# Batch norm of a graph layer from the moments of its input, and the product one stage later

## The chip, the cores and the metric

The kernel runs on one core of a Trainium2 chip. Its engines are TensorE (PE; its loads of stationary operands are listed as PEld), VectorE (DVE), ScalarE (ACT), GpSimd (POOL) and SyncE (SP), which issues loads. The metric is the device time of one execution in microseconds (us). The median of three timed executions is given, and one further execution was profiled.

## The reference, cut to what matters

Four graph layers run one after another on 50000 nodes of 48 features with 50000 edges; each is added to its input and normalised over the features. Only the end of the fourth is touched:

```python
deg = segment_sum(ones, dst)               # with one loop per node
dinv = rsqrt(deg)
h = x @ W
agg = segment_sum(h[src] * dinv[src] * dinv[dst], dst) + b
mean = agg.mean(axis=0)                    # over all nodes
var = jnp.square(agg - mean).mean(axis=0)
y = (agg - mean) * rsqrt(var + 1e-5) * gamma + beta
x = layernorm(x + relu(y))                 # over the 48 features
```

The kernel sums the scaled inputs over the edges first and multiplies by `W` afterwards, so the matrix product acts on a table of 50000 x 48 sums, `ally`.

## The kernel before, in words

128 lanes hold 392 nodes each (50176 places, of which 50000 are nodes; the last lane has only the first 216). The nodes of a lane are treated in 14 groups of 28 (`GN`), so a group is a tile of 128 x 28 x 48 = 128 x 1344 fp32 elements. Stages follow one another, with a barrier of all engines between them; within a stage each engine runs its own list of instructions in order and waits on semaphores. `over_nodes` runs a body over the groups, in pairs, partly in a loop; `over_lagged` does so with steps that belong to earlier groups: `(1, step)` is done for the group before. The stages in order are the sort of the edges, then for each layer an edge stage and a node stage. The last edge stage leaves its sums in `ally` in SBUF. Its code is written out, not looped. Then come the three stages of this document.

`nodes3` computes per group: SP loads the group's own rows of `table3` and its degrees; POOL adds the rows to `ally` (L2240, `n_total`); ACT takes a root and DVE the reciprocal of the degrees plus one, and DVE scales by it (L2258, `n_h`). The product is made by the class `Product`, which the first node stage `nodes0` uses too: PE turns pairs of nodes by a transpose (L2019; 14 per group in chunks of 4, 4, 4, 2), ACT copies the turned chunk from PSUM to SBUF (L2056, `n_xT`), PE multiplies it by the weights (L2031), which stand twice on a diagonal, with the bias as one more row. An fp32 product is two PE instructions in the trace, a transpose is one. DVE copies the result back into `ally` (L2266).

`batch_statistics` computes mean and variance over all nodes: DVE sums `ally` over the nodes (L2315, L2317), PE sums over the lanes by a product with ones, DVE subtracts the mean in 16 chunks (L2325), ACT squares (L2343), DVE sums the squares (L2309), PE sums them (L2357), and a few small instructions give `scale3`.

`finish` scales, shifts and cuts at zero, adds the residual `x3` and normalises: POOL multiplies by `scale3` (L2390) and adds `beta3` (L2393), DVE joins with the residual (L2404), and the class `Norm` does the rest: sum (L1933, `total`), subtraction of the mean (L1935, `centred`), square on ACT (L1958), sum (L1941, `spread`), variance (L1943), root on ACT (L1964), reciprocal (L1950) and scaling (L1952, `fin_out`), which ACT's queue stores. `nodes0` has the same steps around the same product, so its rows show how `Norm` and `Product` run together. `nodes2`, the node stage before the last, takes all degrees of a lane in one tile of 392.

Of the kernel before, what the change touches and what calls it, by code (L numbers as in the profile page):

```python
# [20 lines left out]
P = 128  # L21
# [158 lines left out]
def load_constants(nc, keep, d):  # L180
# [5 lines left out]
                w3=[2 * (D + 1), 2 * D], gamma3=[P, D], beta3=[P, D], zline=[P, NZ],  # L186
                rline=[P, NR], mean=[P, D], scale3=[P, D], upper=[P, HI], lane=[P, P],
# [10 lines left out]
    with ExitStack() as ctx:  # L198
# [3 lines left out]
        for name, shape in (("embT", [NE, NZ]), ("adT", [NE, NE]), ("ejT", [NE, NZ]), ("pairs", [NZ, NZ]),  # L202
# [10 lines left out]
                 ("beta3", d["beta3"].partition_broadcast(P))]  # L213

        N_LOADS = len(loads) + 8 + 8 + 5 * NR

        @block.sync
        def _(sp):
# [1984 lines left out]
def nodes3(nc, c, d, ally):  # L2203

    with ExitStack() as ctx:
        s = Scope(nc, ctx, "n3")
        x = [s.sb(f"x{b}", [P, GN, D]) for b in range(2)]
        total = [s.sb(f"total{b}", [P, GN, D]) for b in range(2)]
        deg = [s.sb(f"deg{b}", [P, GN]) for b in range(2)]
        dm, root, dinv = (s.sb(n, [P, GN]) for n in ("dm", "root", "dinv"))  # L2210
        prod = Product(s, nc, c, "w3")
        h = prod.x
        loaded = s.sems("loaded", 2)
        summed, dm_ready, rooted, inverted, pool_passed, sp_passed = (
            s.sem(n) for n in ("summed", "dm_ready", "rooted", "inverted", "pool_passed", "sp_passed"))
        block = ctx.enter_context(nc.Block())

        def group(u, b):
            return ally[:, bass.ds((2 * u + b) * (GN * D), GN * D)].rearrange("p (t c) -> p t c", c=D)

        @block.sync
        def _(sp):
            def body(u, b, rows):
                g = 2 * u + b
                R = slice(0, rows)
                hold(sp, dm_ready, g - 1, sp_passed)
                hold(sp, summed, g - 1, sp_passed)
                sp.dma_start(x[b][R, :, :].rearrange("p t c -> p (t c)"), node_rows(d["table3"], g, rows, D)).then_inc(
                    loaded[b], 16)
                sp.dma_start(deg[b][R, :], node_rows(d["indeg"], g, rows)).then_inc(loaded[b], 16)  # L2230
            over_nodes(sp, body)

        @block.gpsimd
        def _(pool):
            def body(u, b, rows):
                g = 2 * u + b
                R = slice(0, rows)
                hold(pool, loaded[b], 32 * (u + 1), pool_passed)
                hold(pool, prod.x_ready, g - 1, pool_passed)
                nc.gpsimd.tensor_tensor(total[b][R, :, :], group(u, b), x[b][R, :, :], ALU.add).then_inc(summed, 1)  # L2240
            over_nodes(pool, body)

        @block.vector
        def _(dve):
            v = nc.vector
            prod.place_ones()

            def operands(u, b, rows):
                g = 2 * u + b
                R = slice(0, rows)  # L2250
                wait(dve, loaded[b], 32 * (u + 1))
                v.tensor_scalar_add(dm[R, :], deg[b][R, :], 1.0).then_inc(dm_ready, 1)
                wait(dve, rooted, g + 1)
                v.reciprocal(dinv[R, :], root[R, :]).then_inc(inverted, 1)
                wait(dve, inverted, g + 1)
                wait(dve, summed, g + 1)
                wait(dve, prod.turned, prod.CHUNKS * (g - 1))
                v.tensor_tensor(h[b][R, :, 0:D], total[b][R, :, :], spread(dinv[R, :], D),  # L2258
                                ALU.mult).then_inc(prod.x_ready, 1)

            def keep(u, b, rows):

                R = slice(0, rows)
                y = group(u, b)
                for tiles, product in prod.results(dve, u, b, rows):
                    v.tensor_copy(prod.by_bank(y[:, tiles, :]), product).then_inc(prod.taken, 1)  # L2266

            over_lagged(dve, [(0, operands), (1, keep)])

        @block.tensor  # L2270
        def _(pe):
            prod.tensor_program(pe)

        @block.scalar
        def _(act):
            def body(u, b, rows):
                R = slice(0, rows)
                wait(act, dm_ready, 2 * u + b + 1)
                nc.scalar.activation(root[R, :], dm[R, :], ACT.Sqrt).then_inc(rooted, 1)
                prod.copies(act, u, b, rows)  # L2280
            over_nodes(act, body)


def batch_statistics(nc, c, ally):

    FULLW = NW - (NODES - N)
    CA, CB = FULLW // 8, (NW - FULLW) // 8
# [221 lines left out]
```

## Time and profile before

| | us |
|---|---|
| median of three executions (5253.7 to 5261.01) | 5260.48 |
| the profiled execution | 5253.95 |
| its span | 5252.2 |
| `nodes3` | 152.0 |
| `batch_statistics` | 95.6 |
| `finish` | 175.6 |

Over the whole span PE is busy 57%, DVE 65%, ACT 20% and POOL 52%. The span is the time from the first to the last instruction or transfer; the rest of the execution lies outside it. In the timeline a row gives start, duration, engine, line and operation, output and input, and in brackets how long the engine had been idle and for whom. PE's clock is given as a share: 0.5 is 1.2 GHz and 1.0 is 2.4 GHz.

### The profile page before, as it was taken

What the parts mean: (1) busy time and instruction counts of PE and PEld (TensorE: products, weight loads), DVE (VectorE), ACT (ScalarE), POOL (GpSimd) and SP (SyncE); (2) the same over time, 40 slices, a digit from 0 to 9 for tenths busy, and PEclk for the clock granted to TensorE, in tenths of its full rate; (3) what the DMA queues carried; (4) which work ended last, traced back from release to release, by engine and by line L of the source; (5) the groups of instructions that cost most, each with busy time, mean ns of one, the idle gap of its engine ahead of it and who ended that gap; (6) DMA issues with size and microseconds to landing.
All of it is one profiled execution on the core that took longest, in us unless ns stands there. A gap on an engine that the chain in (4) does not pass through costs nothing. (4 is left out here: it accounts for less than half of the span.)

```text
span 5252.2 us, 60202 instructions
## 1 busy us (share of the span) xinstructions
PE 2995.6 (57%) x17781; PEld 2495.0 (48%) x17781; DVE 3431.1 (65%) x8950; ACT 1056.4 (20%) x2375; POOL 2726.9 (52%) x2445
## 2 busy tenths in 40 slices
PE   3877805541566644355554428888886636666700
PEld 2555502220466644355554425666665636666700
DVE  4787807773444448677779977777777864443489
ACT  2332201110000012000015554444441100000211
POOL 0288777776877722677730017775000047776224
PEclk9999956675555555555555557877885555555555
DMA  1110101115111152122112221111001321111113
GB/s 42 35 33 25 33 3 41 41 41 177 16 19 19 19 52 94 41 39 40 39 29 54 49 40 20 20 20 15 1 1 49 113 67 19 19 19 40 48 37 110
DMA packets 288926, 212.80 MB, mean 41 GB/s; under 512 B 212862, under 2 KB 257696, under 8 KB 288624
## 3 DMA queue, kind: packets, MB, share of 16 engines
q1 hardware_dynamic: 144784, 90.48, 7.2%
q0 software_dynamic: 75072, 50.40, 6.1%
q10 hardware_dynamic: 68768, 68.25, 3.9%
q8 instruction: 147, 2.41, 0.2%
q14 instruction: 155, 1.27, 0.1%
HBM read 129.41 MB, written 79.43 MB: 40 GB/s over the span
## 5 line engine op out<-in xcount | busy, mean ns | idle before, releaser
L1072 POOL DMA_INDIRECT last_rows<-tmp_table,keep_take x391 | 426.9, 1092 | 746.3 <-SPq L1178 627.4
L1072 POOL DMA_INDIRECT l_rows<-tmp_table,keep_take x391 | 399.7, 1022 | 564.0 <-POOLq L172 445.2
L528 POOL DMA_INDIRECT tmp_sorted<-sort_pay,sort_row x391 | 439.8, 1125 | 293.2 <-DVE sort_row L629 174.3
L1072 POOL DMA_INDIRECT l_rows<-tmp_table,l_take x391 | 432.5, 1106 | 149.4 <-issue 118.9
L1072 POOL DMA_INDIRECT gcn_rows<-tmp_table,keep_take x391 | 428.0, 1095 | 134.1 <-issue 118.9
L540 POOL DMA_INDIRECT tmp_sorted<-sort_cnt,sort_row x391 | 392.5, 1004 | 119.1 <-issue 119.1
L1093 DVE TENSOR_TENSOR l_acc<-l_acc,psum 128x49 f32 (+2 forms) x1222 | 267.7, 219 | 237.0 <-PE psum L1150 87.5
L685 DVE SCALAR_TENSOR_TENSOR sort_run<-psum,sort_early 128x392 f32<-128x392 f32 x391 | 196.8, 557 | 230.7 <-PE psum L820 230.7
L1150 PE MATMUL psum<-last_rows,last_hot_main 128*128 128x48 f32 x782 | 176.9, 413 | 225.6 <-ACTq L1084 150.1
L820 PE MATMUL psum<-sort_zw,sort_pohT 128*128 128x392 bf16 x391 | 123.3, 459 | 315.1 <-ACT sort_pohT L896 314.8
L1796 PE MATMUL psum<-l_rows,n_hot 128*128 x784 | 173.7, 414 | 203.3 <-DVE n_hot L1807 203.3
L1150 PE MATMUL psum<-gcn_rows,gcn_hot_main 128*128 128x49 f32 x782 | 176.9, 413 | 189.1 <-ACTq L1084 95.3
L1150 PEld LDWEIGHTS psum<-last_rows,last_hot_main 128*128 128x128 f32 x782 | 170.6, 330 | 231.8 <-issue 231.8
L1796 PEld LDWEIGHTS psum<-l_rows,n_hot 128*128 128x128 f32 x784 | 169.3, 331 | 207.7 <-issue 207.7
L1150 PEld LDWEIGHTS psum<-gcn_rows,gcn_hot_main 128*128 128x128 f32 x782 | 170.6, 330 | 196.0 <-issue 196.0
L1370 DVE TENSOR_REDUCE rel_best<-psum 128x96 f32<-128x768 f32 x196 | 186.2, 950 | 79.5 <-PE psum L1456 78.9
L607 DVE SCALAR_TENSOR_TENSOR sort_run<-psum,keep_before 128x128 f32<-128x128 f32 x782 | 172.3, 285 | 91.8 <-PE psum L768 91.8
L820 PEld LDWEIGHTS psum<-sort_zw,sort_pohT 128*128 128x128 bf16 x391 | 46.6, 131 | 382.3 <-ACT sort_pohT L896 344.4
L1105 DVE TENSOR_TENSOR last_hot_rest<-keep_rest_,keep_lane 128x1024 f32<-128x1024 f32 x49 | 60.0, 1225 | 251.7 <-PE psum L1169 251.7
L1528 PE MATMUL psum<-l_rows,n_hot 128*128 x784 | 173.7, 414 | 88.4 <-DVE n_hot L1549 88.4
L1105 DVE TENSOR_TENSOR gcn_hot_rest<-keep_rest_,keep_lane 128x1024 f32<-128x1024 f32 x49 | 60.0, 1226 | 247.4 <-PE psum L1169 247.4
L1150 PE MATMUL psum<-l_rows,rel_hot_main 128*128 128x48 f32 x782 | 161.6, 388 | 103.1 <-issue 98.4
(332 smaller groups left out, 9043.0 us busy)
## 6 DMA issues: line engine op xcount, KB each, us to landing
flt_gate<-tmp_sorted SPq DMA_DIRECT2D x48, 208.0 KB, 2.4
tmp_table<-n_row ACTq DMA_DIRECT2D x14, 700.0 KB, 3.3
n_x<-tmp_table SPq DMA_DIRECT2D x28, 350.0 KB, 3.2
tmp_table<-sort_hot ACTq DMA_DIRECT2D x14, 686.0 KB, 4.4
sort_hot<-in_x ACTq DMA_DIRECT2D x14, 672.0 KB, 6.8
n_x<-in_x SPq DMA_DIRECT2D x14, 672.0 KB, 4.6
tmp_table<-l_acc ACTq DMA_DIRECT2D x28, 336.0 KB, 5.1
n_x<-tmp_table SPq DMA_DIRECT2D x28, 336.0 KB, 3.0
```

The lines of the kernel that those rows point to most:

```text
L528: nc.gpsimd.indirect_dma_start(out=d["sorted"], in_=pay[:, t, :], in_offset=None, out_offset=bass.IndirectOffsetOnAxis(ap=row[0][:, t:t + ...
L540: nc.gpsimd.indirect_dma_start(out=d["sorted2"], in_=load[k % SLOTS][:, i, :], in_offset=None, out_offset=bass.IndirectOffsetOnAxis(ap=row ...
L607: last = v.scalar_tensor_tensor(junk[:, i, :], ps[:, 4 + at % 2, (i - i0) * P:(i - i0 + 1) * P], 1.5, c["before"][:, :], ALU.is_gt, ALU.mu ...
L685: v.scalar_tensor_tensor(junkw[:, i, :], ps[:, 3 + (t0 + i) % 5, 0:NW], 1.0, woh[k % 3][:, i, :], ALU.mult, ALU.mult, accum_out=extra[:, t ...
L820: t.matmul(ps[:, 3 + (t0 + i) % 5, 0:NW], pohT[k % 2][:, i * P:(i + 1) * P], zw[:, :], start=True, stop=True).then_inc(z_looked, 1)
L1072: self.nc.gpsimd.indirect_dma_start(out=self.msgs[:, j * self.S:(j + 1) * self.S], out_offset=None, in_=table, in_offset=bass.IndirectOffs ...
L1093: self.nc.vector.tensor_tensor(to, to, part, ALU.add).then_inc(done, 1)
L1105: self.nc.vector.tensor_tensor(self.hot_rest[u % 2][:, 0:n, :], spread(self.o.rest[:, w0:w0 + n], P), along(self.c["lane"][:, :], n), ALU. ...
L1150: last = self.nc.tensor.matmul(PSUM_OF[self.nc][:, self.banks[u % 2], i * W:(i + 1) * W], self.hot_main[u % 2][:, i, :], self.msgs[:, (j0 ...
L1370: v.tensor_reduce(to[:, i0:i0 + n, :], ps[:, bank:bank + n, 0:NK].rearrange("p b (r j) -> p b j r", r=NR), AX, ALU.max).then_inc(chosen, 1)
L1528: last = nc.tensor.matmul(ps[:, h % 4, i * W:(i + 1) * W], hot[h % 2][:, i, :], msgs[:, bass.ds(at[i], W)], start=True, stop=True)
L1796: last = nc.tensor.matmul(ps[:, h % 4, i * W:(i + 1) * W], hot[h % 2][:, i, :], msgs[:, bass.ds(at[i], W)], start=True, stop=True)
```

## The change

The mean and variance of a product are taken from its input: the mean of `h W` is the mean of `h` times `W`, and the second moment of column c is the sum over k and m of `W[k,c] S[k,m] W[m,c]`, where `S` is the mean of the outer products of `h` with itself. So `nodes3` no longer multiplies by `W`. It loads all degrees at once (L2234 of the changed kernel) and then, per group, DVE adds the loaded rows (L2258) and scales (L2260) in place in `ally`; DVE sums the columns of the group before (L2253), and PE multiplies each pair of nodes with itself (L2310), all 196 pairs summed in PSUM. After the last group come small steps which give scale and shift, and `w3s`, the weights times scale with the shift as one more row. `batch_statistics` is gone. `finish` turns and multiplies (L2377, L2387, copies by ACT L2429) and joins straight from PSUM (L2410), with its steps one group later than before. POOL has only two memsets left there. PE's part of both stages is written out.

```diff
-                w3=[2 * (D + 1), 2 * D], gamma3=[P, D], beta3=[P, D], zline=[P, NZ],
-                rline=[P, NR], mean=[P, D], scale3=[P, D], upper=[P, HI], lane=[P, P],
+                w3=[2 * D, 2 * D], b3=[P, D], gamma3=[P, D], beta3=[P, D], zline=[P, NZ],
+                rline=[P, NR], upper=[P, HI], lane=[P, P],
...
-            for name, block in (("w0", 0), ("w0", 1), ("w3", 0), ("w3", 1)):
+            for i in range(2):
+                sp.dma_start(c["w3"][i * D:(i + 1) * D, i * D:(i + 1) * D], d["w3"]).then_inc(landed, 16)
+            for name, block in (("w0", 0), ("w0", 1)):
...
+def nodes3(nc, c, d, ally, w3s):
...
+        def _(sp):
+            sp.dma_start(dinv[:, :], d["indeg"][0:NODES].rearrange("(p w) -> p w", p=P)).then_inc(deg_loaded, 16)
+            for g in range(NGN):
+                wait(sp, joined, g - 2)
+                sp.dma_start(x[g % 3][:, :, :].rearrange("p t c -> p (t c)"), node_rows(d["table3"], g, P, D)).then_inc(
+                    x_loaded[g % 3], 16)
...
+            dve.wait_ge(deg_loaded, 16)
+            v.tensor_scalar_add(dinv[:, :], dinv[:, :], 1.0).then_inc(dm_ready, 1)
+            dve.wait_ge(rooted, 1)
+            st.did(v.reciprocal(dinv[:, :], dinv[:, :]))
+            st.wait()
+
+            def reduce_part(k):
+                g, w0, n, rows = parts[k]
+                dve.wait_ge(scaled, g + 1)
+                v.tensor_reduce(part[0:rows, k, :], ally[0:rows, w0 * D:(w0 + n) * D].rearrange("p (t c) -> p c t", c=D),
+                                AX, ALU.add).then_inc(parted, 1)
+
+            for g in range(NGN):
+                dve.wait_ge(x_loaded[g % 3], 16 * (g // 3 + 1))
+                v.tensor_tensor(group(g), group(g), x[g % 3][:, :, :], ALU.add).then_inc(joined, 1)
+                dve.wait_ge(joined, g + 1)
+                v.tensor_tensor(group(g), group(g), spread(dinv[:, g * GN:(g + 1) * GN], D), ALU.mult).then_inc(scaled, 1)
+                for k, (of, _, _, _) in enumerate(parts):
+                    if of == g - 1:
+                        reduce_part(k)
+            reduce_part(len(parts) - 1)
+            dve.wait_ge(parted, len(parts))
+            v.tensor_reduce(sums[:, 0, :], part[:, 0:whole, :].rearrange("p k c -> p c k"), AX, ALU.add).then_inc(
+                totalled, 1)
+            v.tensor_reduce(sums[0:P - 1, 1, :], part[0:P - 1, whole:len(parts), :].rearrange("p k c -> p c k"), AX,
+                            ALU.add).then_inc(totalled, 1)
...
+            dve.wait_ge(squared, 1)
+            v.tensor_scalar(second[:, :], ps[0:2 * D, 0, 0:2 * D], 1.0 / N, None, ALU.mult).then_inc(second_copied, 1)
+            dve.wait_ge(doubled, 1)
+            v.tensor_tensor(inner[:, :], ps[0:2 * D, 3, 0:2 * D], c["w3"][:, :], ALU.mult).then_inc(inner_ready, 1)
...
+            dve.wait_ge(var_rooted, 1)
+            st.did(v.reciprocal(inv[:, :], root[:, :]))
...
+            st.did(v.tensor_tensor(w3s[0:2 * D, :].rearrange("k (i c) -> k i c", i=2),
+                                   c["w3"][:, :].rearrange("k (i c) -> k i c", i=2), along(scale[0:2 * D, :], 2), ALU.mult))
+            st.did(v.tensor_copy(w3s[2 * D:2 * D + 1, :].rearrange("k (i c) -> k i c", i=2),
+                                 along(shift[2 * D:2 * D + 1, :], 2)))
...
+            for g in range(NGN):
+                pe.wait_ge(scaled, g + 1)
+                for w in range(g * GN, (g + 1) * GN, 2):
+                    pair = ally[0:P if w < FULLW else P - 1, w * D:(w + 2) * D]
+                    last = t.matmul(ps[0:2 * D, 0, 0:2 * D], pair, pair, start=(w == 0), stop=(w == NW - 2))
+            last.then_inc(squared, 1)
+            pe.wait_ge(totalled, 2)
+            t.matmul(ps[0:D, 1, 0:P], sums[:, 0, :], c["ones"][:, :], start=True, stop=False)
+            t.matmul(ps[0:D, 1, 0:P], sums[0:P - 1, 1, :], c["ones"][0:P - 1, :], start=False, stop=True).then_inc(summed, 1)
+            pe.wait_ge(second_copied, 1)
+            t.matmul(ps[0:2 * D, 3, 0:2 * D], second[:, :], c["w3"][:, :], start=True, stop=True).then_inc(doubled, 1)
+            pe.wait_ge(mean_copied, 1)
+            t.matmul(ps[:, 2, 0:D], mean_in[:, :], c["w3"][0:D, 0:D], start=True, stop=True).then_inc(averaged, 1)
+            pe.wait_ge(inner_ready, 1)
+            t.matmul(ps[:, 4, 0:2 * D], c["ones"][0:2 * D, :], inner[:, :], start=True, stop=True).then_inc(varied, 1)
...
+def finish(nc, c, d, ally, w3s):
...
-                g = 2 * u + b
-                R = slice(0, rows)
-                hold(pool, joined, g - 1, pool_passed)
-                nc.gpsimd.tensor_tensor(scaled[b][R, :, :], ally[R, bass.ds(g * (GN * D), GN * D)].rearrange(
-                    "p (t c) -> p t c", c=D), along(c["scale3"][R, :], GN), ALU.mult).then_inc(shifted, 1)
-                hold(pool, shifted, 2 * g + 1, pool_passed)
-                nc.gpsimd.tensor_tensor(scaled[b][R, :, :], scaled[b][R, :, :], along(c["beta3"][R, :], GN),
-                                        ALU.add).then_inc(shifted, 1)
-            over_nodes(pool, body)
+            for i in range(2):
...
+            def turn(g, j):
+                q = CHUNKS * g + j
+                wait(pe, turned_copied, q - 1)
+                for i, w in enumerate(pairs(j)):
+                    at = (g * GN + w) * D
+                    last = t.transpose(p_h[0:2 * D, j % 2, i * P:(i + 1) * P], ally[:, at:at + 2 * D], c["ident"][:, :])
+                last.then_inc(turned, 1)
+            def multiply(g, j):
+                q = CHUNKS * g + j
+                pe.wait_ge(turned_copied, q + 1)
+                if j == 0:
+                    wait(pe, joined, 2 * (g - 1))
+                for i, w in enumerate(pairs(j)):
+                    at = w % BANK * D
+                    last = t.matmul(p_y[g % 2][:, w // BANK, at:at + 2 * D], hT[j % 2][:, i * P:(i + 1) * P], w3s[:, :],
+                                    start=True, stop=True)
+                last.then_inc(multiplied, 1)
+            pe.wait_ge(ones_ready, 2)
+            for g in range(NGN):
+                for j in range(CHUNKS):
+                    turn(g, j)
+                    if j:
+                        multiply(g, j - 1)
+                    elif g:
+                        multiply(g - 1, CHUNKS - 1)
+            multiply(NGN - 1, CHUNKS - 1)
...
+                for tiles, product in ((slice(0, two), p_y[b][:, 0:2, 0:BANK * D]),
+                                       (slice(two, GN), p_y[b][:, 2:3, 0:(GN - two) * D])):
+                    nc.vector.scalar_tensor_tensor(Product.by_bank(y[:, tiles, :]), product, 0.0,
+                                                   Product.by_bank(x[b][:, tiles, :]), ALU.max, ALU.add).then_inc(joined, 1)
...
-            over_lagged(dve, [(1, lambda *at: norm.variance(dve, *at)), (0, join), (1, result)])
+            over_lagged(dve, [(2, lambda *at: norm.variance(dve, *at)), (1, join), (2, result)])
...
-            over_lagged(act, [(1, lambda *at: norm.deviation(act, *at)), (0, lambda *at: norm.squares(act, *at)),
-                              (1, store)])
+            over_lagged(act, [(2, lambda *at: norm.deviation(act, *at)), (0, copies),
+                              (1, lambda *at: norm.squares(act, *at)), (2, store)])
...
-        nodes3(nc, c, d, ally)
-        batch_statistics(nc, c, ally)
-        finish(nc, c, d, ally)
+        w3s = keep.sb("w3s", [2 * D + 1, 2 * D])
+        nodes3(nc, c, d, ally, w3s)
+        finish(nc, c, d, ally, w3s)
```

What stands on DVE in a steady group of `nodes3` before (`n_h` is what is multiplied, `ally` takes the product from PSUM in two pieces):

```order
L2252 TENSOR_SCALAR n_dm<-n_deg 128x28
L2254 RECIPROCAL n_dinv<-n_root 128x28
L2258 TENSOR_TENSOR n_h<-n_total,n_dinv 128x28x48
L2266 COPY keep_ally<-psum 128x960
L2266 COPY keep_ally<-psum 128x384
```

And in the changed `nodes3`, the second and third group, on DVE (`n_x` is the loaded rows, `n_part` the column sums of the group before):

```order
L2258 TENSOR_TENSOR keep_ally<-keep_ally,n_x 128x1344
L2260 TENSOR_TENSOR keep_ally<-keep_ally,n_dinv 128x1344
L2253 TENSOR_REDUCE n_part<-keep_ally 128x48
L2258 TENSOR_TENSOR keep_ally<-keep_ally,n_x 128x1344
L2260 TENSOR_TENSOR keep_ally<-keep_ally,n_dinv 128x1344
L2253 TENSOR_REDUCE n_part<-keep_ally 128x48
```

The addition came from POOL, the column sum from `batch_statistics`; the copies from PSUM are gone, and so are the small steps on degrees within the group.

What stands on ACT in `finish` before, groups 1 and 2:

```order
L1964 ACTIVATE fin_norm_root<-fin_norm_var 128x28
L1958 ACTIVATE fin_norm_square<-fin_norm_centred 128x1344
L2420 DMA out<-fin_out 128x1344
L1964 ACTIVATE fin_norm_root<-fin_norm_var 128x28
L1958 ACTIVATE fin_norm_square<-fin_norm_centred 128x1344
L2420 DMA out<-fin_out 128x1344
```

And in the changed `finish` (`fin_hT` is the turned chunk; the root is that of two groups before, the square that of one before):

```order
L1966 ACTIVATE fin_norm_root<-fin_norm_var 128x28
L2429 ACTIVATE fin_hT<-psum 96x512 x3
L2429 ACTIVATE fin_hT<-psum 96x256
L1960 ACTIVATE fin_norm_square<-fin_norm_centred 128x1344
L2434 DMA out<-fin_out 128x1344
```

The four copies now stand between a root and a square, on the one queue.

## Rows read from the trace of the kernel before

**Rows 1.** Windows of three stages: window, length, busy us (instructions) per engine, clock, DMA share, GB/s.
```profile
4829.00:4981.00 152.00, 118.72 (x588) 114.39 (x588) 53.96 (x73) 32.37 (x70) 42.32 (x14) 0.54 0.21 65
4981.00:5076.60 95.60, 8.15 (x36) 7.83 (x36) 86.17 (x38) 19.18 (x17) 0.00 (x0) 0.50 0.00 0
5076.60:5252.20 175.60, 0.00 (x0) 0.00 (x0) 161.24 (x98) 21.68 (x28) 101.55 (x28) 0.50 0.31 110
```

**Rows 2.** Timeline of `nodes3`: start, us, engine, line, operation, count, idle before.
```profile
4840.95 1.92 PE L2019 MATMUL psum<-keep_ident,n_h 128*98 128x128 f32 x8 [13.40 <-DVE n_h L2258]
...
4842.05 0.60 ACT L2056 ACTIVATE n_xT<-psum 98x512 f32<-98x512 f32 x1 [8.31 <-PE psum L2019]
...
4842.79 2.00 PE L2031 MATMUL psum<-keep_w,n_xT 98*128 98x96 f32 x8
...
4847.51 1.86 PE L2031 MATMUL psum<-keep_w,n_xT 98*128 98x96 f32 x8
4847.76 0.38 ACT L2056 ACTIVATE n_xT<-psum 98x256 f32<-98x256 f32 x1 [1.48 <-PE psum L2019]
...
4850.51 1.06 PE L2019 MATMUL psum<-keep_ident,n_h 128*98 128x128 f32 x4 [1.13 <-DVE n_h L2258]
...
4860.72 1.06 PE L2019 MATMUL psum<-keep_ident,n_h 128*98 128x128 f32 x4 [1.26 <-DVE n_h L2258]
```

**Rows 3.** Timeline of `finish`, DVE beside POOL, and the end.
```profile
5126.39 4.02 DVE L1952 TENSOR_TENSOR fin_out<-fin_norm_centred,fin_norm_inv 128x1344 f32<-128x1344 f32 x1
...
5246.66 1.56 DVE L1952 TENSOR_TENSOR fin_out<-fin_norm_centred,fin_norm_inv 128x1344 f32<-128x1344 f32 x1
5248.25 0.34 ACTq L2420 DMA_DIRECT2D out<-fin_out  x1
```

**Rows 4.** Timeline of `nodes2`, its start on DVE.
```profile
3992.35 0.36 DVE L1536 TENSOR_SCALAR n_dinv<-n_dinv 128x392 f32<-128x392 f32 x1 [3.62 <-DMA n_dinv<-tmp_indeg]
...
3993.31 2.60 DVE L1538 RECIPROCAL n_dinv<-n_dinv 128x392 f32<-128x392 f32 x1 [0.59 <-ACT n_dinv L1595]
```

**Rows 5.** Timeline of `nodes0`, ACT and DVE.
```profile
1923.13 1.31 ACT L1958 ACTIVATE n_norm_square<-n_norm_centred 128x1344 f32<-128x1344 f32 x1
...
1924.47 1.55 DVE L1941 TENSOR_REDUCE n_norm_spread<-n_norm_square 128x28 f32<-128x1344 f32 x1 [1.92 <-ACT n_norm_square L1958]
...
1926.27 0.23 ACT L1964 ACTIVATE n_norm_root<-n_norm_var 128x28 f32<-128x28 f32 x1 [1.72 <-DVE n_norm_var L1943]
...
2109.34 1.54 DVE L1941 TENSOR_REDUCE n_norm_spread<-n_norm_square 128x28 f32<-128x1344 f32 x1
...
2111.01 1.62 DVE L2159 SCALAR_TENSOR_TENSOR n_y<-psum,n_kept 128x960 f32<-128x960 f32 x2
...
2114.25 1.56 DVE L1935 SCALAR_TENSOR_TENSOR n_norm_centred<-n_norm_total,n_y 128x1344 f32<-128x1344 f32 x1
...
2117.72 1.55 DVE L1941 TENSOR_REDUCE n_norm_spread<-n_norm_square 128x28 f32<-128x1344 f32 x1
```

**Rows 6.** Groups of `batch_statistics`: count, busy us, mean ns, idle before.
```profile
L2309 DVE TENSOR_REDUCE bn_part<-bn_square 128x48 f32<-128x1296 f32 x8 | 18.7, 2338 | 0.0
L2315 DVE TENSOR_REDUCE bn_part<-keep_ally 128x48 f32<-128x10368 f32 x1 | 17.4, 17435 | 0.8 <-PEq L172 0.8
...
L2332 DVE RECIPROCAL bn_inv<-bn_root 128x48 f32<-128x48 f32 x1 | 0.5, 455 | 0.3 <-ACT bn_root L2346 0.3
...
L2334 DVE TENSOR_TENSOR keep_scale<-bn_inv,keep_gamma 128x48 f32<-128x48 f32 x1 | 0.2, 207 | 0.0
```

**Rows 7.** Windows at two clocks within `nodes3`, columns as in rows 1.
```profile
4880.00:4885.00 5.00, 4.67 (x41) 4.48 (x42) 1.74 (x3) 2.29 (x5) 2.99 (x1) 1.00 0.15 22
...
4840.90:4979.20 138.30, 118.72 (x588) 114.39 (x588) 47.88 (x66) 32.15 (x69) 36.34 (x12) 0.55 0.18 56
```

**Rows 8.** POOL memsets by form: the 1x512 one of the sort stage.
```profile
L520 POOL MEMSET sort_early<- 1x512 f32 x2 | 1.4, 720 | 0.1
```

**Rows 9.** Timeline of the last edge stage, PE.
```profile
4820.52 7.03 PE L1169 MATMUL psum<-last_rows,last_hot_rest 128*128 x32
```

More of the change, by code:

```diff
@@ new lines, in finish @@
+def finish(nc, c, d, ally, w3s):
+    PER, BANK = 8, 10
+    CHUNKS = -(-GN // PER)
+    K = 2 * D + 1
+    with ExitStack() as ctx:
+        s = Scope(nc, ctx, "fin")
+        x = [s.sb(f"x{b}", [P, GN, D]) for b in range(2)]
+        y = s.sb("y", [P, GN, D])
+        out = [s.sb(f"out{b}", [P, GN, D]) for b in range(2)]
+        hT = [s.sb(f"hT{i}", [K, PER // 2 * P]) for i in range(2)]
+        norm = Norm(s, nc, "norm")
+        p_h, p_y = s.ps([P, 2, 512]), [s.ps([P, 3, 512]) for b in range(2)]
+        loaded, stored = s.sems("loaded", 2), s.sems("stored", 2)
+        ones_ready, turned, turned_copied, multiplied, joined, built = (
+            s.sem(n) for n in ("ones_ready", "turned", "turned_copied", "multiplied", "joined", "built"))
@@ L2216, in nodes3, with pairs @@
         block = ctx.enter_context(nc.Block())
-        def group(u, b):
-            return ally[:, bass.ds((2 * u + b) * (GN * D), GN * D)].rearrange("p (t c) -> p t c", c=D)
+        def pairs(j):
+            return list(range(PER * j, min(PER * (j + 1), GN), 2))
         @block.sync
@@ L2224, in body @@
                 g = 2 * u + b
-                R = slice(0, rows)
[L2226 to L2235, printed above, removed]
-                g = 2 * u + b
[L2237 to L2240, printed above, removed]
-            over_nodes(pool, body)
@@ L2243, in _ @@
[L2243 to L2268, printed above, removed]
@@ L2362, in finish @@
-def finish(nc, c, d, ally):
-    with ExitStack() as ctx:
-        s = Scope(nc, ctx, "fin")
-        x = [s.sb(f"x{b}", [P, GN, D]) for b in range(2)]
-        scaled = [s.sb(f"scaled{b}", [P, GN, D]) for b in range(2)]
-        y = s.sb("y", [P, GN, D])
-        out = [s.sb(f"out{b}", [P, GN, D]) for b in range(2)]
-        norm = Norm(s, nc, "norm")
-        loaded, stored = s.sems("loaded", 2), s.sems("stored", 2)
-        shifted, joined, built, pool_passed = (s.sem(n) for n in ("shifted", "joined", "built", "pool_passed"))
-        block = ctx.enter_context(nc.Block())
-        @block.sync
-        def _(sp):
-            def body(u, b, rows):
-                g = 2 * u + b
-                wait(sp, joined, g - 1)
+                wait(sp, joined, 2 * (g - 1))
@@ L2400, in join @@
                 g = 2 * u + b
[L2401 removed]
+                two = 2 * BANK
                 wait(dve, loaded[b], 16 * (u + 1))
[L2403 to L2407 removed]
+                wait(dve, multiplied, CHUNKS * (g + 1))
+                for tiles, product in ((slice(0, two), p_y[b][:, 0:2, 0:BANK * D]),
+                                       (slice(two, GN), p_y[b][:, 2:3, 0:(GN - two) * D])):
+                    nc.vector.scalar_tensor_tensor(Product.by_bank(y[:, tiles, :]), product, 0.0,
+                                                   Product.by_bank(x[b][:, tiles, :]), ALU.max, ALU.add).then_inc(joined, 1)
+                wait(dve, joined, 2 * (g + 1))
+                norm.centre(dve, u, b, rows, y[:, :, :])
             def result(u, b, rows):
```

179 lines of the change are left out of this document (74 added, 105 removed).

## The prediction

> **What bounds the kernel now.** I began with the page: a span of 5252.2 us in an execution of 5253.95 us, one core, and a chain that ends in the stage `finish` on VectorE (DVE). The change touches only the last three stages, so I then took the busy time of each engine per stretch [rows 1]. `nodes3` lasts 152.0 us, `batch_statistics` 95.6 us, `finish` 175.6 us: 423.2 us in all, and the 4829 us before them keep their instructions. Each stage has a different limit. In `nodes3` TensorE (PE) is busy 118.7 of 152 us; in `batch_statistics` DVE is busy 86 of 95.6 us and everything waits for it; in `finish` DVE is busy 161 of 175.6 us. The DMA engines are busy 0.21 and 0.31 of the time there, so the loads are no limit.
>
> The timeline of `nodes3` shows one group of 28 nodes per lane every 10.2 us (PE starts turning a group at 4850.51 and the next at 4860.72), of which PE idles 1.26 us for DVE's `n_h`: 8.95 us of PE work per group [rows 2]. In `finish` DVE takes 4.02 us for a product of 1344 elements while GpSimd (POOL) works beside it, and 1.56 us for the same instruction at the end, when POOL is done [rows 3]. So part of the 175.6 us is not work but the presence of POOL.
>
> **The change part by part.** The product with the weights leaves `nodes3` and goes, with scale and shift folded into the weights, into `finish`. `batch_statistics` goes altogether. `nodes3` now adds, scales and sums on DVE, while PE forms the second moment. I price each new stage from its start.
>
> *`nodes3`, start.* The degrees come in one load of 128x392, then add, root, reciprocal, all before the first group. `nodes2` does precisely this: 3.6 us of waiting, 0.96 from the add over the root to the reciprocal, 2.6 for it [rows 4]. Sum 7.2 us.
>
> *`nodes3`, per group.* DVE issues an add and a multiply of 1344 elements, both dependent, at 1.56 us [rows 3] plus 0.03 us between dependent instructions (a square that starts at 1923.13 and takes 1.31 us is followed at 1924.47) [rows 5]: 2 x 1.59. The column sum reads across nodes (48 sums of 28 strided elements). The trace has it in two forms: 17.4 us for 216 nodes is 0.0807 us a node, 2.338 us for 27 nodes is 0.0866 [rows 6]; 28 nodes are 2.26 to 2.42 us, I take 2.35. A group is 5.53 us, 14 groups 77.4 us.
>
> PE does 14 products of 96 by 96 columns per group beside it, each two instructions. No row shows this shape. Above it stands the turning of a group (98 columns loaded, 128 streamed) at 0.213 us an instruction (four in 1.06 us, of which the last ends 0.42 after its start) [rows 2]; below it the same work at the full clock, 41 instructions in 4.67 us or 0.114 us [rows 7]. So 28 instructions take 3.2 to 6.0 us. Scaled by columns, 96 for 128, the upper one is 0.16 us, an estimate: 4.5 us, hidden behind DVE's 5.53 us. At 6.0 us PE would set the pace and cost 14 x 0.45 = 6 us more.
>
> *`nodes3`, end.* Two sums of the partials (eight or nine and seven terms, at 0.08 us a term about 1.3 us), a product with ones (two fp32 products, about 0.9 us, an estimate from the four instructions above), a copy 0.3, another product 0.5, then on DVE about ten small instructions at 0.21 us with 0.03 us between them, a reciprocal of 48 at 0.46 and a root at 0.23 on ScalarE (ACT) [rows 5, 6]: 2.4 + 0.5 + 0.3 = 3.2, with the waits 4.0. Sum 7.0 us. The barrier to the next stage is 0.9 us (DVE idles 0.8 us at the present one ahead of the first column sum) [rows 6]. The last group's PE work (4.5 us) lies beside 2.35 + 2.35 + 1.3 us of sums on DVE. `nodes3` is then 7.2 + 77.4 + 7.0 + 0.9 = 92.5 us.
>
> *`finish`, start.* PE first waits for two POOL memsets of 1x512 at 0.72 us each [rows 8], with 0.2 us before them: 1.7 us. Then the first group must pass PE. In `nodes3` the first turning starts at 4840.95 and the third chunk's product ends at 4849.37 (4847.51 + 1.86) [rows 2]; the first two chunks of turning for the next group cost 0.85, the last chunk 0.8. That is 10.1 us until DVE may join group 0.
>
> *`finish`, per group.* Three limits compete.
> DVE: `nodes0` runs the same list of instructions, the join from PSUM included, and, where POOL is quiet, goes from one spread to the next in 2117.72 - 2109.34 = 8.38 us [rows 5]. Two small instructions of 0.09 us each, which `finish` lacks, come off: 8.2 us. With POOL gone from `finish`, this holds throughout.
> PE: the same 42 instructions per group as now, 8.95 us at the clock of 1.2 GHz.
> The loop through ACT's queue: on ACT the root of group g-2 stands ahead of the copies of group g, and the square of g-1 behind them. Going round once: the last copy 0.38 us, square to spread 1.34, spread to root 1.80, root 0.23, the next group's first copy 0.60, and from its end to the last copy's start 5.11 us, since PE turns and multiplies in between (4842.65 to 4847.76) [rows 2, 5]. That is 9.46 us; ACT starts its next instruction some 0.1 us early, so 9.4.
> The longest decides: 9.4 us at 1.2 GHz. At 2.4 GHz PE needs 4.8 us (42 x 0.114), the loop some 2.3 us less than 9.4, PE's part in it being halved, and DVE's 8.2 decides. The granted clock averages 0.55 in the present product loop (0.5 is 1.2 GHz, 1.0 is 2.4 GHz), which is a tenth of its time at the high level, and in 4880 to 4885 it is 1.00 throughout [rows 7]. PE will be more continuously busy than now (0.5 us idle per group for 1.26), so I give the high level a sixth of the time: 9.4 - 1.2 / 6 = 9.2 us; 13 further groups are 119.6 us.
>
> The Trainium skill, page "TensorE: Matmul & The Clock Gate", section "Part 4: PE-mode transpose", says that transposes do not count as activity that raises the clock. The window 4880 to 4885 at 1.00 lies inside the mixture of transposes and products which `finish` inherits, so this trace does not bear the rule out for the mixture. By the rule at its strictest `finish` would stay at 9.4 us a group, 2.6 us more in all.
>
> *`finish`, end.* From the last product DVE joins, sums and centres in 4.8 us (2111.01 to 2114.25 + 1.56) [rows 5], scales the group before (0.36 + 1.56 = 1.9, under which the square hides), then spread to root 1.8, root 0.25, reciprocal 0.35 and the last output 1.56: 10.6 us. The store is issued at 5248.25 and the span ends at 5252.2: 4.0 us [rows 3]. `finish` is 1.7 + 10.1 + 119.6 + 10.6 + 4.0 = 146.0 us.
>
> *Costed at nothing:* two small loads of constants fewer and one broadcast more, in a queue of over sixty; POOL's loss of its 28 additions and multiplications in `finish` and 14 in `nodes3` (its queue then holds only the memsets, and nobody waits on it later); the third buffer of `x`, whose load is asked for two groups ahead, 11 us for under 5 us of transfer. If that cover failed, the next group would wait for what is left of its transfer.
>
> **The sum.** 4829.0 + 92.5 + 146.0 = 5067.5 us of span, against 5252.2. Outside the span lie 1.75 us, so 5069.3 in an execution like the profiled one, 184.7 us less. The profiled execution was 6.5 us under the median of the three timed (5260.48), so the forecast for the median is 5076 us, a ratio of 0.965.
>
> **Rivals.**
> 1. *The clock rises for most of `finish`.* PE has only short idle times there, and no product waits for a barrier. Then DVE's 8.2 us decides: 13 us less, 5063 us. Against it: in `nodes3`, almost as dense, the high level was granted for a tenth of the time.
> 2. *The loop is longer than I make it.* ACT's queue also holds the stores, each of which waits for DVE's output of g-2, and in the loop over groups every wait reads a register. A store that comes 1 us late delays the next root and so the next copy. The present pace of the product stage, 10.2 us, gives 13 us more, 5089 us; at 11.5 us a group it is 5106 us. Nothing in `nodes0` shows a late store, but `nodes0` has more slack.
> 3. *PE sets the pace in `nodes3`.* 6.0 us a group: 5082 us. For it: both nearest fp32 shapes take 0.21 us. Against it: each of them has one operand of 128 columns.
> 4. *Slower than before.* PE's whole program in these stages is now written out rather than looped; if its code came in late, PE would wait within every group. That would have to cost 185 us over the 28 groups of the two stages, that is 6.6 us a group for 28 and 42 instructions: about 0.19 us on each, doubling them. The edge stage just ahead is written out too, and PE runs 32 of its instructions in 7.03 us, 0.22 us each, without a gap [rows 9]. So nothing seen here speaks for it. Its time would be over 5260 us.
> 5. *The change does not do what it says*, in that the second moment and the folded weights cost a serial tail far beyond 7 us. Even at 0.5 us for each of the twenty small steps it is 4 us more, 5080 us.
>
> **How the numbers follow.** The forecast (5070 to 5084) 0.50; rival 1 0.15; rival 2 0.20; rival 3 0.08, rival 5 0.05; rival 4 0.01, and 0.01 for no change from causes not seen. The unknown costs reach from -13 (DVE's floor) to +13 (today's pace) and +6 (PE in `nodes3`), and other stages vary by some 7 us between executions (5253.7 to 5261.0): 5052 to 5104 us. A difference within 0.2% is what a measurement of this kernel cannot tell from none. Faster 0.98, same 0.01, slower 0.01.
>
> **What would show it.** `nodes3` at 92 us with DVE busy nearly throughout and PE idle about 1 us a group; column sums at 2.3 to 2.4 us; a PE product pair at 0.3 to 0.4 us; about 7 us between the last column sum and the first turning. In `finish`, `fin_out` and `fin_norm_centred` at 1.56 us each, a group every 9.2 us, the first join about 12 us after the stage's start, ACT's copies waiting for roots at low clock. The forecast is wrong if `finish` takes over 10 us a group, if DVE's instructions stay at 3 to 4 us without POOL, or if the stages ahead move by more than 7 us.

## The result, and the profile after

| | before | after |
|---|---|---|
| median, us (four executions each) | 5257.36 (5253.7 to 5261.01) | 5065.2 (5062.46 to 5068.27) |
| profiled execution, us | 5253.95 | 5068.27 |
| its span, us | 5252.2 | 5066.6 |
| from the start of `nodes3` to the end, us | 423.2 | 231.7 |

The ratio is 0.9635, with a 95% interval from 0.9618 to 0.9651. The changed kernel is faster by 192 us in the medians, 186 us in the two profiled executions. The median before is now that of four executions; the forecast started from that of the first three, 5260.48. Of the 191.5 us between 423.2 and 231.7, 95.6 are `batch_statistics`, some 62 `nodes3` and some 34 `finish`.

The three stages of [rows 1] are now two, in windows of the changed kernel (window, length, busy us and instructions of PE, PEld, DVE, ACT, POOL, then granted clock, DMA share and GB/s):

```profile
4834.90:4924.40 89.50, 50.48 (x402) 47.38 (x402) 82.88 (x62) 1.04 (x3) 0.00 (x0) 0.77 0.35 111
4924.40:5066.60 142.20, 112.14 (x588) 106.26 (x588) 115.13 (x112) 49.26 (x84) 0.98 (x2) 0.60 0.38 136
```

DVE is busy 83 of 89.5 us in the first; in the second both DVE (115) and PE (112) leave gaps in 142 us, so neither alone sets the time. The dividing line between the stages is SP's first load and POOL's first memset of `finish`, at 4925.0, so `nodes3` is 90.1 and `finish` 141.6 us.

The timeline of `nodes3`, DVE and PE, its start, its third group and one later instance of PE's work (start, us, what, and in brackets the idle time before it and what ended it):

```profile
4837.39 0.36 DVE L2245 TENSOR_SCALAR n_dinv<-n_dinv 128x392 f32<-128x392 f32 x1 [3.46 <-DMA n_dinv<-tmp_indeg]
4838.35 2.60 DVE L2247 RECIPROCAL n_dinv<-n_dinv 128x392 f32<-128x392 f32 x1 [0.60 <-ACT n_dinv L2325]
4840.99 1.56 DVE L2258 TENSOR_TENSOR keep_ally<-keep_ally,n_x 128x1344 f32<-128x1344 f32 x1
4842.58 1.56 DVE L2260 TENSOR_TENSOR keep_ally<-keep_ally,n_dinv 128x1344 f32<-128x1344 f32 x1
4844.06 1.55 DVE L2258 TENSOR_TENSOR keep_ally<-keep_ally,n_x 128x1344 f32<-128x1344 f32 x1
...
4849.43 1.55 DVE L2258 TENSOR_TENSOR keep_ally<-keep_ally,n_x 128x1344 f32<-128x1344 f32 x1
4851.02 1.56 DVE L2260 TENSOR_TENSOR keep_ally<-keep_ally,n_dinv 128x1344 f32<-128x1344 f32 x1
4852.49 2.44 DVE L2253 TENSOR_REDUCE n_part<-keep_ally 128x48 f32<-128x1344 f32 x1
4852.63 2.62 PE L2310 MATMUL psum<-keep_ally 128*96 128x96 f32 x28 [0.98 <-DVE keep_ally L2260]
4854.85 1.55 DVE L2258 TENSOR_TENSOR keep_ally<-keep_ally,n_x 128x1344 f32<-128x1344 f32 x1
...
4879.67 4.22 PE L2310 MATMUL psum<-keep_ally 128*96 128x96 f32 x28 [2.82 <-DVE keep_ally L2260]
```

DVE has no gap: add, scale, column sum, 5.42 us from the add at 4849.43 to the one at 4854.85. PE does its 28 instructions in 2.62 us at the high clock and in some 4.2 us across both levels, and waits for DVE each time.

The timeline of `finish` at the low clock, one turn of the loop through ACT's queue. [Rows 5] has the same `Norm` instructions in `nodes0`:

```profile
4963.01 1.06 PE L2377 MATMUL psum<-keep_ident,keep_ally 128*96 128x128 f32 x4
...
4963.38 0.23 ACT L1966 ACTIVATE fin_norm_root<-fin_norm_var 128x28 f32<-128x28 f32 x1 [1.84 <-DVE fin_norm_var L1945]
4963.38 1.62 DVE L2410 SCALAR_TENSOR_TENSOR fin_y<-psum,fin_x 128x960 f32<-128x960 f32 x2
4963.56 1.14 ACT L2429 ACTIVATE fin_hT<-psum 96x512 f32<-96x512 f32 x2
4964.20 2.02 PE L2387 MATMUL psum<-keep_w3s,fin_hT 97*128 97x96 f32 x8
...
4968.46 1.56 DVE L1954 TENSOR_TENSOR fin_out<-fin_norm_centred,fin_norm_inv 128x1344 f32<-128x1344 f32 x1
...
4969.19 0.38 ACT L2429 ACTIVATE fin_hT<-psum 96x256 f32<-96x256 f32 x1 [1.49 <-PE psum L2377]
4969.48 1.31 ACT L1960 ACTIVATE fin_norm_square<-fin_norm_centred 128x1344 f32<-128x1344 f32 x1
...
4970.82 1.55 DVE L1943 TENSOR_REDUCE fin_norm_spread<-fin_norm_square 128x28 f32<-128x1344 f32 x1 [0.80 <-ACT fin_norm_square L1960]
...
4972.62 0.23 ACT L1966 ACTIVATE fin_norm_root<-fin_norm_var 128x28 f32<-128x28 f32 x1 [1.83 <-DVE fin_norm_var L1945]
```

From root to root 9.24 us. ACT has waited 1.84 us for the variance (DVE). Meanwhile the first turned chunk lay ready behind the root, PE having turned it by 4962.42, and the turning of the second ends at 4964.07 (4963.01 + 1.06). So the first copy starts as soon as the root is out, the second right behind it, and PE's products at 4964.20 wait for the first: its weight loads had been idle for 0.56 us. DVE in turn waits 0.80 us for the square, which stood behind the last copy, and that waited 1.49 us for PE. The ring runs through all three engines. `fin_out` takes 1.56 us everywhere; in [rows 3] it took 4.02 us beside POOL.

The waits of `finish` by sum (us in total, times, longest):

```profile
ACT fin_hT L2429 <- PE psum L2377: 54.4, 32, 5.1
ACT fin_norm_root L1966 <- DVE fin_norm_var L1945: 27.3, 14, 2.2
...
PE psum L2387 <- ACT fin_hT L2429: 9.6, 5, 3.5
DVE fin_norm_spread L1943 <- ACT fin_norm_square L1960: 8.6, 9, 2.2
```

### The profile page after: what moved, and what is told of

Its sections match the earlier page's. It is cut to its first block and busy times, and to the rows that moved or that the text cites. A ratio compares the mean times of both kernels' runs of the same rounds, so it can differ in the third digit from the quotient of the medians.

```text
span 5066.6 us, 60291 instructions
## 1 busy us (share of the span) xinstructions
PE 3042.3 (60%) x18147; PEld 2537.6 (50%) x18147; DVE 3326.4 (66%) x8916; ACT 1033.4 (20%) x2347; POOL 2584.6 (51%) x2405
```

## The experiments

The theory after the result: DVE sets the pace of `nodes3`, PE's second moment is hidden; in `finish` the loop through ACT's queue sets it at the low clock and DVE at the high one; POOL's absence is what makes DVE's instructions short. All periods below run from one `fin_norm_spread` to the next on DVE, from the profiled execution of each kernel. A stage counts from SP's first load in it to that of the next, or to the end of the span. Five versions were timed once: the later root, the busy POOL, the thinned second moment and the thinned product on a chip where the kernel before took 5250.05 us (one execution), the running sum on another where its median was 5259.09 us. The first chip is some 9 us faster ahead of `nodes3`, so their totals are not set against 5065.2 us; the stages are, and they start alike: `nodes3` takes 89.9 to 90.1 us wherever it is unedited.

**The root behind two copies: breaks the loop.**

```diff
-            over_lagged(act, [(2, lambda *at: norm.deviation(act, *at)), (0, copies),
-                              (1, lambda *at: norm.squares(act, *at)), (2, store)])
+            over_lagged(act, [(0, lambda *at: copies(*at, range(2))), (2, lambda *at: norm.deviation(act, *at)),
+                              (0, lambda *at: copies(*at, range(2, CHUNKS))), (1, lambda *at: norm.squares(act, *at)), (2, store)])
```

> The changed kernel, but in finish ACT takes the root of two groups before after the second of the four copies, not ahead of the first. Theory (the loop through ACT's queue sets 9.2 us a group at the low clock): the first copy no longer waits for the root, PE's 8.95 us decides, a group at clock 0.5 takes 8.9 to 9.0 us, PE's idle time before L2387 (0.56 us a group) goes, finish is 2 to 4 us shorter than 141.6. Rival (PE's own stream takes 9.2 us and the copies are late because of it): 9.2 us a group, finish unchanged within 1 us.

Measured: 5050.95 us, `finish` 133.7 us. The thirteen periods are 8.21 to 8.35 us but for one of 8.75. The square is almost never late any more, and PE waits instead; the waits of its `finish` and a piece of its timeline:

```profile
PE psum L2387 <- ACT fin_hT L2429: 16.1, 7, 4.1
...
DVE fin_norm_spread L1943 <- ACT fin_norm_square L1960: 1.7, 2, 1.4
...
4959.09 2.02 PE L2387 MATMUL psum<-keep_w3s,fin_hT 97*128 97x96 f32 x8 [2.79 <-ACT fin_hT L2429]
...
4965.98 1.54 DVE L1943 TENSOR_REDUCE fin_norm_spread<-fin_norm_square 128x28 f32<-128x1344 f32 x1
...
4989.14 1.86 PE L2387 MATMUL psum<-keep_w3s,fin_hT 97*128 97x96 f32 x8
...
4997.89 1.86 PE L2387 MATMUL psum<-keep_w3s,fin_hT 97*128 97x96 f32 x8
...
4999.76 1.55 DVE L1943 TENSOR_REDUCE fin_norm_spread<-fin_norm_square 128x28 f32<-128x1344 f32 x1 [0.31 <-ACT fin_norm_square L1960]
```

So the loop was the limit, and the gain of 7.9 us is 4 to 6 us larger than I expected. Some 2.4 us of it are the clock: this execution was granted 0.67 in `finish`, and at 0.67 the unedited kernel takes 139.2 us (below), which leaves 5.5. For the rest I had PE wrong as the next limit at the low clock, in two ways. Its own pace isn't 8.95 us, as before the change, but 8.75: where it waits for nothing, the same product of a group starts at 4989.14 and the next group's at 4997.89. And it isn't the limit on average: PE comes out of a stretch at the high clock with a lead (it waits 2.79 us at 4959.09), and at the low one loses only 8.75 - 8.35 = 0.4 us of it per group. The one period of 8.75 us ends at 4999.76, at the end of the longest low stretch, and is PE's own pace, with the square 0.31 us late. That the lead is used up there is argued from these rows, not isolated.

**POOL busy beside `finish`.** Two products that nobody reads, in the place of the old ones:

```diff
+                nc.gpsimd.tensor_tensor(idle[:, :, :], ally[:, bass.ds(g * (GN * D), GN * D)].rearrange(
+                    "p (t c) -> p t c", c=D), along(c["gamma3"][:, :], GN), ALU.mult).then_inc(idled, 1)
+                nc.gpsimd.tensor_tensor(idle[:, :, :], idle[:, :, :], along(c["beta3"][:, :], GN),
+                                        ALU.add).then_inc(idled, 1)
```

> The changed kernel with POOL doing, beside finish, the same two operations of 128x1344 per group as before the change, on a tile that nobody reads. Theory (POOL's presence stretches DVE's instructions with two SBUF operands): fin_out and fin_norm_centred grow from 1.56 to between 2.7 and 4.0 us, a group takes 11.5 to 13.5 us, finish 175 to 190 us, the whole 5100 to 5115 us. Rival (the 4.0 us of before came from the order of its own dependencies): all DVE instructions stay at 1.56 us and finish at 142 us.

Measured: 5100.09 us, `finish` 181.4 us, the group 12.1 to 12.5 us but for the last two. Its timeline, DVE and POOL:

```profile
4965.05 3.03 POOL L2376 TENSOR_TENSOR fin_idle<-keep_ally,keep_gamma 128x1344 f32<-128x1344 f32 x1 [5.10 <-DVE fin_y L2425]
...
4966.32 3.18 DVE L1937 SCALAR_TENSOR_TENSOR fin_norm_centred<-fin_norm_total,fin_y 128x1344 f32<-128x1344 f32 x1
4968.26 4.13 POOL L2379 TENSOR_TENSOR fin_idle<-fin_idle,keep_beta 128x1344 f32<-128x1344 f32 x1 [0.18 <-POOL fin_idle L2376]
...
4969.77 4.04 DVE L1954 TENSOR_TENSOR fin_out<-fin_norm_centred,fin_norm_inv 128x1344 f32<-128x1344 f32 x1
4973.73 1.54 DVE L1943 TENSOR_REDUCE fin_norm_spread<-fin_norm_square 128x28 f32<-128x1344 f32 x1
```

`centred` and `fin_out` gain 1.62 and 2.48 us, 4.1 us of the 12.4 a group. The rows fit a turn at a time: POOL's multiplication ends at 4968.08, and `centred` ends 1.42 us later, about its length alone; POOL's addition starts at 4968.26, lasts 1.1 us longer than the multiplication, about what is left of `centred`, and ends at 4972.39; `fin_out` ends 1.42 us after that. The sums over one input (1.54 us) and the joins from PSUM aren't stretched. The Trainium skill, page "SBUF — State Buffer", section "SBUF: two separate sides", says just this: a GpSimd instruction that reads SBUF and a VectorE one with two inputs in SBUF take an exclusive lock, whoever starts first, and the other stands fully blocked. The trace agrees, with the ends 1.42 us apart as its number.

**The kernel before without POOL in `finish`.** DVE does both steps itself:

```diff
-                hold(pool, joined, g - 1, pool_passed)
+                return
...
+                nc.vector.tensor_tensor(scaled[b][R, :, :], ally[R, bass.ds(g * (GN * D), GN * D)].rearrange(
+                    "p (t c) -> p t c", c=D), along(c["scale3"][R, :], GN), ALU.mult).then_inc(shifted, 1)
+                wait(dve, shifted, 2 * g + 1)
+                nc.vector.tensor_tensor(scaled[b][R, :, :], scaled[b][R, :, :], along(c["beta3"][R, :], GN),
+                                        ALU.add).then_inc(shifted, 1)
```

> The kernel before, but the two operations of scale and shift in finish run on DVE instead of POOL, nothing else. Theory (POOL's presence costs DVE as much as it takes from it): DVE's group is 8.15 + 2 x 1.58 = 11.3 us against 12.3, finish about 165 us against 175.6, the whole 8 to 13 us less. Rival (POOL really relieves DVE): DVE's instructions were slow for another reason, a group is 12.3 + 3.1 us, finish 215 us.

Measured, in three rounds: 5255.13 us (5248.77 to 5258.73) beside 5259.09 (5256.06 to 5264.89), a ratio of 0.9989 (0.998 to 0.9999). Its `finish` takes 169.5 us for 175.4 (both from SP's first load), a period 11.33 to 11.5 us for mostly 12.1 to 12.3. Groups of its `finish` (count, busy us, mean ns, idle before):

```profile
L2409 DVE SCALAR_TENSOR_TENSOR fin_y<-fin_scaled,fin_x 128x1344 f32<-128x1344 f32 x14 | 21.8, 1558 | 0.5
L1952 DVE TENSOR_TENSOR fin_out<-fin_norm_centred,fin_norm_inv 128x1344 f32<-128x1344 f32 x14 | 21.8, 1558 | 0.5
L2406 DVE TENSOR_TENSOR fin_scaled<-fin_scaled,keep_beta 128x1344 f32<-128x1344 f32 x14 | 21.8, 1558 | 0.5
L2403 DVE TENSOR_TENSOR fin_scaled<-keep_ally,keep_scale 128x1344 f32<-128x1344 f32 x14 | 21.8, 1556 | 5.2 <-DMA fin_x<-tmp_x 5.0
```

The period was right; `finish` was expected at about 165 us and the total 8 to 13 us lower, and it is 4 us lower. I had overlooked that the last two groups of the kernel before run after POOL is done, at 8.14 and 8.15 us; without POOL they pay 11.33 each, which takes back 6.4 of the 9.3 us that the other eleven gain. The first spread comes 2.9 us earlier, and the stage is 5.9 us shorter in the profiled executions. The period and the stage tell it, the total hardly does (the interval ends at 0.9999): two extra instructions on DVE (3.1 us) cost a little less than the collisions they end (4.1 us). The change gains in `finish` because both steps vanish from both engines, not because they left POOL.

**A second moment of one pair per group.**

```diff
-                for w in range(g * GN, (g + 1) * GN, 2):
+                for w in range(g * GN, g * GN + 2, 2):
```

> The changed kernel, but nodes3 forms the second moment from one pair of nodes per group, 14 of 196 products. Theory (PE is hidden behind DVE's 5.4 us a group): nodes3 stays at 90.1 us within 0.7 us. Rival (PE, at the low clock 4.4 us a group, or its reads of the same rows slow DVE): a group falls below 5.3 us and nodes3 by 2 us or more.

The kernel leaves out 182 of the 196 pairs. Measured: 5052.21 us, `nodes3` 89.6 us beside 90.1. PE is busy 11.8 us there instead of 50.5, and 0.5 us are gained: its work was hidden. The 0.5 us are DVE's: its column sums take 2.39 us for 2.42, and it is busy 82.4 us for 82.9.

**A quarter of the product in `finish`.**

```diff
-                for i, w in enumerate(pairs(j)):
+                for i, w in list(enumerate(pairs(j)))[:1]:
```

> The changed kernel, but in finish each chunk is multiplied for its first pair only, so three quarters of the product are left out. Theory (PE's work lies in the loop, and DVE with 8.3 us is the next limit): every group takes 8.3 to 8.4 us whatever the clock, finish is 130 to 134 us instead of 141.6, DVE is busy in over 95% of the steady part. Rival (the store's queue or the loads hold the group at 9.2): unchanged at 9.2 us a group and 141 us.

What is left are 4 of the 14 pairs of a group. Measured: 5046.36 us, `finish` 128.4 us, all periods 8.20 to 8.35 us. So DVE's own chain is 8.2 to 8.35 us, and the loop needs PE in it. The stage came out below the 130 to 134 us expected since the filling shrank too: the first join comes 6.4 us after the stage's start for 11.2 us. A window of its steady part, columns as above:

```profile
4928.00:5030.00 102.00, 57.56 (x256) 48.77 (x256) 99.25 (x98) 43.15 (x73) 0.00 (x0) 0.60 0.41 152
```

**Columns as a running sum.** The strided sum of a group goes; the group is added elementwise to a tile, and the tile is summed once at the end.

```diff
-                v.tensor_reduce(part[0:rows, k, :], ally[0:rows, w0 * D:(w0 + n) * D].rearrange("p (t c) -> p c t", c=D),
-                                AX, ALU.add).then_inc(parted, 1)
+                    v.tensor_tensor(into, into, group_k, ALU.add).then_inc(parted, 1)
```

> The changed kernel, but in nodes3 DVE adds each group to a running tile of 28 x 48 sums (a contiguous addition of 1344 elements) instead of summing its columns with a stride; the strided sum comes once at the end, in two pieces of 28 terms. Theory (DVE's list sets the pace): a group falls from 5.38 to 4.7 us, 14 groups save 9 us, the two sums at the end cost 3 us more, nodes3 82 to 85 us. Rival (PE takes over as the limit, 28 x 0.16 = 4.5 us at the low clock and waiting for each scaling): a group stays above 5.1 us and nodes3 above 88 us.

Measured: 5060.44 us, `nodes3` 81.6 us for 90.1, a group 4.53 us where I had expected 4.7. Groups of its `nodes3`:

```profile
L2263 DVE TENSOR_TENSOR n_part<-n_part,keep_ally 128x1344 f32<-128x1344 f32 x6 | 9.3, 1551 | 0.0
...
L2275 DVE TENSOR_REDUCE n_sums<-n_part 128x48 f32<-128x1344 f32 x1 | 2.4, 2395 | 0.0
L2277 DVE TENSOR_REDUCE n_sums<-n_part 127x48 f32<-127x1344 f32 x1 | 2.4, 2386 | 0.0
```

An addition with 1344 results costs 1.55 us where the strided sum of the same elements costs 2.4 us. In all, the column work within the groups falls from 34.1 to 22.1 us, a few copies and a memset included; the two sums at the end cost 3.3 us more than before (4.8 for 1.5), which leaves 8.7, and 8.5 was measured. PE did not become the limit.

**Both of these, beside the changed kernel once more.** The first edit and the running sum together, and the changed kernel unedited, in five rounds on one chip.

> The changed kernel with both of these edits: the root after the second copy in finish, and the running sum in nodes3. Theory: the savings are in different stages and add up, 6 to 8 us in nodes3 and 1 to 4 us in finish, some 5055 us, ratio to the kernel before 0.961 to 0.963. Rival (both are taken back by the clock, which is granted less when PE idles more): 5065 us.

> The changed kernel itself, timed beside the version with both edits on the same chip. All theories: 5065 us within 4, ratio 0.9635 to the kernel before within its interval.

| | median, us | ratio to before (95%) | `nodes3` | `finish` | clock in `finish` |
|---|---|---|---|---|---|
| changed, again | 5065.62 (5062.41 to 5069.34) | 0.9632 (0.9619 to 0.9645) | 90.0 | 139.2 | 0.67 |
| both edits | 5052.61 (5047.65 to 5056.32) | 0.9607 (0.9594 to 0.962) | 81.6 | 134.1 | 0.61 |

The version with both is 13 us faster than the changed kernel, with no overlap of the times, and more than the 7 to 12 us that the two savings expected add up to, since `finish` gained 5.1 us where 1 to 4 were expected. Of the versions that leave nothing out it is the fastest on its chip. The clock of `finish` varies between executions, so the loop is read at equal clocks: at 0.67 the changed kernel has 139.2 us and the one with the root moved 133.7; at 0.60 and 0.61 it is 141.6 and 134.1 us. The loop was worth 5.5 and 7.5 us. Without it 0.4 us lie between the two clocks, where the unedited stage has 2.4.

## Why the prediction was right, point by point

The forecast of 5076 us is 11 us above the median. The ratio, 0.965 for 0.9635, and the stated range of 5052 to 5104 us hold; the narrower span to which I gave a chance of 0.50, 5070 to 5084 us, was missed by 5 us. By the number alone rival 1 with 5063 us would have come closer, and its mechanism did not come true, so the steps have to decide:

| step | predicted | measured |
|---|---|---|
| stages ahead of `nodes3` | 4829.0 | 4834.9 |
| `nodes3`: start | 7.2 | 6.1 |
| groups | 14 x 5.53 = 77.4 | 75.8 |
| end | 7.0 | 7.1 |
| barrier | 0.9 | 1.2 |
| `finish`: memsets | 1.7 | 1.1 |
| first group through PE | 10.1 | 10.1 |
| 13 further groups, first join to last | 119.6 | 115.7 |
| last group | 10.6 | 10.6 |
| store to the end | 4.0 | 4.0 |
| span | 5067.5 | 5066.6 |

*The span agrees to 1 us by cancellation.* The stages from `nodes3` on came out at 231.7 us against 238.5: 6.8 us too high. The stages ahead, whose instructions are the same, took 5.9 us longer than in the profiled execution before. That is scatter, for which I had allowed 7 us, and that it offset the 6.8 is luck. In the other profiled runs `nodes3` started at 4821.6 to 4826.9 on one chip and at 4833.3 to 4836.1 on another, so it differs between chips as well as between executions. The forecast for an execution like the profiled one, 5069.3 us, was thus 1.0 us too high. The 6.5 us that I added to reach the median went the wrong way: the profiled execution after the change is the slowest of its four, 3.1 us above their median. 1.0, 6.5 and 3.1 make the 11 us.

*The start of `nodes3`* was 1.1 us too long by a slip of reading. The 3.6 us of [rows 4] is DVE's idle time, which begins before the stage's own load is issued: here it is 3.46 us by the profile, but only 2.5 us from SP's first instruction at 4834.9.

*The group in `nodes3`* was priced at 5.53 and took 5.37 to 5.43 us (5.49 once, where the column sum is in two parts). The addition and the scaling took what their rows said (1.55, 1.56), the sum 2.42, the upper end of its 2.26 to 2.42, but an instruction that doesn't depend on the one before starts about 0.1 us ahead of its end (4842.58 + 1.56 against 4844.06 above). I had added the 0.03 us between dependent ones twice and none of this overlap.

*PE beside it.* The estimate of 0.16 us for an instruction of 96 by 96 columns, scaled by columns, was close: 28 take 4.79 us at the low clock, 0.17 each, and 2.62 us at the high one. The row at the low clock, in the columns above:

```profile
4901.34:4906.13 4.79, 4.79 (x28) 4.55 (x28) 4.75 (x3) 0.00 (x0) 0.00 (x0) 0.50 0.00 0
```

With the second moment thinned, `nodes3` lost only 0.5 us, so rival 3 is refuted. The terms costed at nothing showed nothing either: after the first load DVE waits for no rows in `nodes3`, nor for the residual in `finish`. The chain of twenty small steps at the end came out within 0.1 us, which ends rival 5; its last rows:

```profile
4916.76 0.80 DVE L2266 TENSOR_REDUCE n_sums<-n_part 128x48 f32<-128x384 f32 x1
...
4919.92 0.25 DVE L2273 TENSOR_TENSOR n_inner<-psum,keep_w 96x96 f32<-96x96 f32 x1 [1.58 <-PE psum L2316]
...
4923.66 0.21 DVE L2299 COPY keep_w3s<-n_shift 1x96 f32<-1x96 f32 x1
```

*The memsets* took 0.98 us for two, where [rows 8] had 0.72 us each.

*The groups in `finish`*: 8.90 us on average from the first join to the last (8.87 from spread to spread) for 9.2, the largest miss, 3.9 us. The mechanism was right: at the low clock the loop decides, at the high one DVE. Two sizes were off. The loop is 9.18 to 9.25 us and not 9.4: root to first copy 0.18, first to last copy 5.63, to the square 0.29, to the spread 1.34, to the root 1.80; I had 0.2 us more in these, since the first copy starts before the root has ended and the square before the last copy has. And DVE's pace held in more groups than the sixth I gave it: in 5 of 13, two of which come at the end, the last with nothing of PE left beside it, while the others lie in stretches at the high clock (timeline in windows of 5 us: 4980 to 4990 at 0.74 and 0.94, 4995 to 5010 at 0.88, 1.00, 0.99). (8 x 9.22 + 5 x 8.31) / 13 is 8.87. The loop's size is 0.11 of the 0.33 us, the number of groups at DVE's pace most of the rest. How many stretches at the high clock fall in `finish` is a matter of the execution: 0.60, 0.60, 0.63 and 0.67 were granted in four runs of the same stage, with 141.6, 141.0, 139.3 and 139.2 us. PE's own limit, priced at 8.95 us from the stage before, is 8.75 in the new one; since the loop was longer, this cost nothing.

*Rival 1* (the clock rises for most of `finish`) did not come true: 0.60 on average, a fifth of the time. *Rival 2* (a longer loop, with stores that come late) neither: no period exceeds 9.25 us. *Rival 4* had no sign: eight of PE's instructions take 1.86 to 2.02 us in one piece at the low clock and 1.03 at the high one. The ends of the range were set a little beyond their terms: 13 and 7 make 20 where it has 24, and 13, 6 and 7 make 26 where it has 28.

*POOL's part.* That DVE's instructions would return to 1.56 us was read from [rows 3] and held for all 28; putting POOL back brought 4.04 us and 40 us for the stage.

## What to carry to other kernels

Where a queue serves two engines in turn, add the steps once around the ring and compare the sum with each engine's own work: here one root moved behind two copies gave 5 to 8 us. An engine that has a lead from faster stretches can fall back for a few groups without being the bound, so compare averages and not the slow level. A lead so used was read here, not isolated. And read an idle time ahead of an instruction from the stage's own start, not from the end of the stage before.

## What was not expected of the hardware

- The granted clock does not follow PE's busy share in these rows. In `nodes3` before, the mixture of turnings and products kept PE busy 118.7 of 138.3 us at 0.55 [rows 7]; in the new one PE is busy 50.5 of 89.5 us, in bursts of products only, and 0.77 is granted. With a second moment of one pair per group (11.8 of 89.6 us) it is 0.50. And in `finish`, from 4930 to 4980, PE is busy 4.87 to 5.00 us of every 5 at 0.50.
- Cutting the products in `finish` to 112 of 392 instructions left the clock at 0.60, with PE busy 57.6 of 102 us. The unedited stage was granted 0.60 to 0.67, so this run shows no effect of the products on the clock, and does not tell them from the 196 turnings.
- A sum over strided columns costs DVE 2.42 us for 1344 elements where an addition elementwise costs 1.55 us and a copy of as many 0.85 us.
